# Local layers: lower bound of the squared norms on ScalarE, rotation products written head by head

**Trace summary.** How to read it: one execution, slowest core, us unless ns; L and a number is a source line. 1 busy time by engine, 2 the same in 40 slices (tenths; PEclk the granted TensorE clock), 3 DMA queues, 4 the chain that set the end, 5 groups by cost and what they waited for, 6 DMA issues and landing times. The chain is left out here.

```text
span 3283.8 us, 137108 instructions
## 1 busy us (share of the span) xinstructions
PE 3147.2 (96%) x59429; PEld 1952.0 (59%) x59460; DVE 3025.6 (92%) x3353; ACT 2388.2 (73%) x4288; POOL 2630.8 (80%) x1408
## 2 busy tenths in 40 slices
PE   7997999999999999999999999999999999998997
PEld 4554666656666666666566665666566666654554
DVE  6888999999999999999999999999999999965888
ACT  6875577767777777777677776777777777767896
POOL 1228988988898888898898988899888888863667
PEclk9998999999999999999999999999999999998998
DMA  3001433434433444334334334443344343340000
GB/s 98 2 1 59 125 113 118 123 118 124 124 118 118 126 125 123 118 118 131 115 119 126 116 116 122 131 124 118 114 129 124 113 124 118 118 156 1 2 11 18
DMA packets 229229, 336.46 MB, mean 102 GB/s; under 512 B 39062, under 2 KB 151060, under 8 KB 228244
## 3 DMA queue, kind: packets, MB, share of 16 engines
q1 hardware_dynamic: 228628, 327.68, 33.0%
HBM read 124.14 MB, written 102.76 MB: 69 GB/s over the span
## 5 line engine op out<-in xcount | busy, mean ns | idle before, releaser
L829 PE MATMUL psum<-w_qkv,f_xs 128*128 128x512 f32 x2304 | 1050.1, 602 | 3.6 <-DVE f_times_sin L1246 2.0
L1428 POOL TENSOR_TENSOR f_rotated<-f_times_cos,f_times_sin 128x1024 f32<-128x1024 f32 x384 | 908.1, 2365 | 9.4 <-DVE f_times_sin L1246 9.3
L829 PEld LDWEIGHTS psum<-w_qkv,f_xs 128*128 128x128 f32 x2304 | 433.8, 192 | 520.9 <-issue 512.0
L1436 POOL TENSOR_TENSOR f_rotated<-f_rotated,f_rnorm 128x1024 f32<-128x1024 f32 x384 | 725.0, 1905 | 9.5 <-ACT f_rnorm L1064 9.5
L1073 ACT COPY f_qkT<-psum 128x1024 f32<-128x1024 f32 x384 | 370.6, 1015 | 381.3 <-PE psum L841 381.1
L1420 POOL TENSOR_TENSOR f_probs<-f_probs,f_rowsum 128x1024 f32<-128x1024 f32 x192 | 365.1, 1902 | 280.1 <-DVE f_rowsum L1287 277.2
L1053 ACT ACTIVATE f_squares<-psum 128x1024 f32<-128x1024 f32 x384 | 393.1, 1024 | 192.5 <-PE psum L829 187.9
L1245 DVE TENSOR_TENSOR f_times_cos<-psum,rot 128x1024 f32<-128x1024 f32 x384 | 465.8, 1213 | 56.9 <-ACT f_squares L1053 56.2
L1246 DVE TENSOR_TENSOR f_times_sin<-psum,rot 128x1024 f32<-128x1024 f32 x384 | 464.4, 1209 | 0.0
L1253 DVE TENSOR_REDUCE f_sumsq<-f_squares 128x16 f32<-128x1024 f32 x384 | 454.2, 1183 | 0.5 <-issue 0.5
L1414 POOL TENSOR_TENSOR f_probs<-f_probs,f_negmax 128x1024 f32<-128x1024 f32 x192 | 365.8, 1905 | 1.1 <-DVE f_negmax L1278 1.1
(11 more groups left out here) (178 smaller groups left out, 5278.4 us busy)
## 6 DMA issues: line engine op xcount, KB each, us to landing
f_v_moved<-f_v SPq DMA_DIRECT2D x768, 128.0 KB
turned_blocks<-w_qkv SPq DMA_DIRECT2D x192, 512.0 KB, 2.6
f_probsT<-turned_blocks SPq DMA_DIRECT2D x768, 128.0 KB
w_qkv<-in_l_wqkv SPq DMA_DIRECT2D x18, 512.0 KB, 3.9
w_o<-in_l_wo SPq DMA_DIRECT2D x6, 512.0 KB, 4.8
w_qkv<-in_ctxT SPq DMA_DIRECT2D x1, 2048.0 KB, 8.2
w<-in_l_w SPq DMA_DIRECT2D x6, 341.0 KB
out<-x_f_result SPq DMA_DIRECT2D x7, 256.0 KB, 2.2
```

The lines of the kernel that those rows point to most:

```text
L829: mm = pe.matmul(pairs[i][:, j * BANK:(j + 1) * BANK], xs[g % 2][:, u % GB, :], w_qkv[:, part * INNER + j * BANK:part * INNER + (j + 1) * ...
L1428: pool.tensor_tensor(rotated[u % 2][:, part].rearrange("p h (s d) -> p s h d", s=2), halves(times_cos[part][:, :]), halves(times_sin[part] ...
L1436: pool.tensor_tensor(rt, rt, rnorm[u % 2][:, part * H:(part + 1) * H].unsqueeze(2).broadcast_to([P, H, HD]), ALU.mult).then_inc(normalised ...
```

**Timings so far.**

| what | value |
|---|---|
| time, median of three runs | 3280.01 us (3269.23 to 3285.22) |
| profiled execution: span | 3283.8 us |
| TensorE busy | 3147.2 us (96%) |
| VectorE busy | 3025.6 us (92%) |
| GpSimd busy | 2630.8 us (80%) |
| ScalarE busy | 2388.2 us (73%) |

**Reference program.**

```python
def l2norm(t):
    return t / jnp.maximum(jnp.linalg.norm(t, axis=-1, keepdims=True), 1e-12)

def attn_layer(x, Wqkv, qs, ksc, Wo):
    qkv = x @ Wqkv
    q, k, v = jnp.split(qkv, 3, -1)
    ...
    q = l2norm(q) * qs
    k = l2norm(k) * ksc
    freqs, scale = rotary_tables(n)
    cos, sin = (jnp.cos(freqs), jnp.sin(freqs))
    q = q * cos * scale + rotate_half(q) * sin * scale
    inv = 1.0 / scale
    k = k * cos * inv + rotate_half(k) * sin * inv
    out = local_attention(q, k, v)
    ...
    return out @ Wo
```

**Patch.** The clamp on VectorE goes. ScalarE computes relu(s - 1e-24) and then the logarithm of that plus 1e-24, which is the same lower bound, with two constants that GpSimd sets at the start. The two rotation products are written head by head (head, half, 32 numbers) rather than halves first, and GpSimd adds them as flat rows.

```diff
+        norm_floor, under_floor = sb("norm_floor", [P, 1]), sb("under_floor", [P, 1])
...
-                act.wait_ge(eps_made, 1)
+                act.wait_ge(eps_made, 3)
...
             halves = lambda t: t.rearrange("p (s h d) -> p s h d", s=2, h=H)
+            by_half = lambda t: t.rearrange("p (h s d) -> p s h d", s=2, h=H)
...
                 def reciprocal_norms(u):
                     exp_tables()
-                    act.wait_ge(clamped, u + 1)
+                    act.wait_ge(summed[0], u + 1)
+                    act.wait_ge(summed[1], u + 1)
...
-                    act.activation(rnorm[u % 2][:, :], sumsq[u % 2][:, :], ACT.Ln).then_inc(norm_logged, 1)
+                    act.activation(rnorm[u % 2][:, :], sumsq[u % 2][:, :], ACT.Relu, bias=under_floor[:, 0:1]).then_inc(clamped, 1)
+                    act.wait_ge(clamped, u + 1)
+                    act.activation(rnorm[u % 2][:, :], rnorm[u % 2][:, :], ACT.Ln, bias=norm_floor[:, 0:1]).then_inc(norm_logged, 1)
...
-                    dve.tensor_tensor(halves(times_cos[part][:, :]), halves(taken), table(0), ALU.mult)
-                    dve.tensor_tensor(halves(times_sin[part][:, :]), halves(taken)[:, ::-1], table(1), ALU.mult).then_inc(producted[part], 1)
+                    dve.tensor_tensor(by_half(times_cos[part][:, :]), halves(taken), table(0), ALU.mult)
+                    dve.tensor_tensor(by_half(times_sin[part][:, :]), halves(taken)[:, ::-1], table(1), ALU.mult).then_inc(producted[part], 1)
...
-                @each(UNITS)
-                def clamp_norms(u):
-                    dve.wait_ge(summed[0], u + 1)
-                    dve.wait_ge(summed[1], u + 1)
-                    dve.tensor_scalar(sumsq[u % 2][:, :], sumsq[u % 2][:, :], NORM_EPS2, None, ALU.max).then_inc(clamped, 1)
...
-                    clamp_norms(step)
...
-                    pool.tensor_tensor(rotated[u % 2][:, part].rearrange("p h (s d) -> p s h d", s=2),
-                                       halves(times_cos[part][:, :]), halves(times_sin[part][:, :]), ALU.add).then_inc(rotations[part], 1)
+                    pool.tensor_tensor(rotated[u % 2][:, part].rearrange("p h d -> p (h d)"),
+                                       times_cos[part][:, :], times_sin[part][:, :], ALU.add).then_inc(rotations[part], 1)
...
+            pool.memset(norm_floor[:, :], NORM_EPS2).then_inc(eps_made, 1)
+            pool.memset(under_floor[:, :], -NORM_EPS2).then_inc(eps_made, 1)
```

More of the change, by code:

```diff
@@ L1337, in dve @@
                 sum_squares(0, 1)
-                clamp_norms(0)
                 products(1, 0)
@@ L1343, in dve @@
                 sum_squares(1, 1)
-                clamp_norms(1)
                 for step in range(2, UNITS):
```

**Estimate beforehand.** TensorE was taken to bound the local layers, VectorE close behind. VectorE's load falls by 7%, GpSimd's by another 6%; about a third of the 65 us ceiling, 22 us, comes back: 3258 us, range 3226 to 3286.

**After the run.** The edit hardly moved the run time (-0.45%).

| what | before | after |
|---|---|---|
| median of 18 runs | 3282.5 us (3269.23 to 3289.53) | 3267.39 us (3252.12 to 3279.09) |
| ratio, 95% interval | | 0.9955 (0.994 to 0.9969) |
| profiled execution: span | 3283.8 us | 3265.0 us |
| VectorE busy | 3025.6 us (92%) | 2886.4 us (88%) |
| ScalarE busy | 2388.2 us (73%) | 2458.3 us (75%) |

What follows compares the result with a forecast made beforehand.

Steps and rivals of the forecast that it cites:

- ceiling of 65: Local layers: only TensorE's 40 idle us and some short stalls could come back, estimated at about 65 us.
- two terms of relief: Local layers: VectorE loses about 0.95 us a unit, 180 us over 192 units; GpSimd's sums give 0.9 us a unit back.
- second term of the relief: GpSimd's rotation sums: written straight, two a unit take 1.9 us each instead of 2366 ns, giving 0.9 us back.
- strongest way to the other side: VectorE's four products a unit: strided writes cost 25%, adding 1.2 us; about 3310 us; slower by over 0.5% had 0.07.
- ScalarE's price: ScalarE in the local layers: one more activation of 32 columns a row, about 0.23 us and a semaphore.

**Why the prediction was right in its range, and where steps missed.**

The forecast was 3258 us with a range of 3226 to 3286, a gain of 22 us; measured were 3267.39 us and a ratio of 0.9955 (0.994 to 0.9969), a gain of 15. A gain of over 0.5% had the largest chance, 0.56; the measured 0.45% falls in the class below it, which had 0.37, with an interval that reaches into both.

The main cause of the outcome: the change takes 0.73 us a unit from VectorE, 139 us in all (busy 3025.6 to 2886.4), and VectorE wasn't the bound. In 2600 us of the local layers VectorE became busy for 131 us less (2510.78 to 2379.51), and its wait for ScalarE's squares, which wait for TensorE's projections, grew by 130 us (46.6 to 177.0). TensorE, busy for 2560 of those 2600 us, is the first bound, with GpSimd's loop just behind it. What came back is mainly what VectorE's load had held up, about 11 us when executions of like granted clock are compared: with 983 ns of other work put in the old place, which nothing waits for, the kernel took 3279.54 us, a ratio to before of 1.0007 (0.999 to 1.0023).

That the forecast came this near is luck in part. The 22 us were a third of a ceiling of 65, a share that was chosen and not worked out from the waits. Of the two terms of relief that stood behind it, VectorE's was 180 us and measured 139, and GpSimd's, 0.9 us a unit, measured nothing.

Point by point:

- That TensorE bounds the local layers and VectorE stands close behind was right as far as it went, and incomplete. GpSimd's loop was not counted among the bounds. With half of the output projection left out, an estimated 175 us of TensorE's work, the changed kernel fell by only 29 us, to 3238.0 us, and the chain of waits, followed back from the last instruction, was GpSimd's for 54% of the span, with 26% of time in which an engine waited for nothing that the profile shows. With GpSimd's sum made shorter instead, that chain was TensorE's for 84%. With both it was 3217.66 us, GpSimd's for 48% again, so even both together leave a loop of about the old length, in which TensorE waits for the mixing's inputs. These pass from VectorE's row sums over GpSimd, VectorE's transpose and two transfers; which of those steps holds the rest stays open.
- That the lower bound was long because it waits for GpSimd was right. It took 924 ns in the mean before, and 189 of its 192 instructions ended 35 to 44 ns after GpSimd's rotation sum. In a kernel with a shorter sum one began 0.04 us after another GpSimd instruction and lasted 1.89 us, until that one ended; the shortest took 170 ns. The Trainium skill, page "SBUF — State Buffer", section "Who interferes with whom", has the rule for it: a tensor_scalar between tiles in SBUF can take the pair of ports that VectorE shares with GpSimd, a lock for a whole instruction, while a tensor_reduce never does. These traces agree: a tensor_reduce put in the lower bound's place, beside the same GpSimd sums, took 974 to 1009 ns in all of its 190 instructions.
- That VectorE would lose 0.95 us a unit, 180 us in all, was too much. Its busy time fell by 139 us, 0.73 us a unit: the instruction's recorded length was taken for what its engine gets back, though its record shared 0.08 us with each neighbour's where it was looked at. The rest of the difference stays open.
- The step that missed altogether is the second term of the relief: that two sums a unit written straight would take 1.9 us instead of 2.37 and give GpSimd 0.9 us back. They gave nothing. The flat sum took 2363 ns against 2366, and with the layout alone the kernel took 3277.01 us, a ratio of 0.9995 (0.9982 to 1.0009). The product that was taken for the price (1904 ns) differs from the sum in more than its output: its second operand is 16 numbers broadcast. With such an operand the flat sum took 1902 ns, so the sum is long for its second full operand. The Trainium skill, page "GPSIMD Engine Reference", section "Elementwise — side-by-side cycle accounting", puts down the cost of a tensor_tensor there to its two inputs taking turns at the read port. The 2363 ns with two full inputs, whatever the output's layout, agree with that; that the 16 broadcast numbers are shorter because they take fewer such turns is a reading that no run here shows.
- What that step is worth: the kernel whose sum really was 0.46 us shorter took 3256.59 us, 11 us below the changed kernel (8 at like clock), close to the 3258 that were forecast for a GpSimd relieved by as much. As the forecast was a chosen share, this closeness proves little.
- That VectorE's writes by head would cost nothing was right: the cosine product took 1212 ns with the layout alone and 1213 before. So the strongest way to the other side, 25% on four products, did not come about.
- ScalarE's price was too low: one activation of 0.23 us was expected. The new one took 317 ns and the logarithm grew from 229 to 321 ns, and both now take a bias from a tile: 0.41 us a unit by their lengths. The Trainium skill, page "ScalarE: Activation LUTs", section "What ACT_TABLE_LOAD costs", states that each such operand adds about 93 ns; the logarithm's 92 agree. The added 0.41 us cost no time that shows, as ScalarE no longer waits for the lower bound (46.0 us in the 2600 before).

**What to carry to other kernels.**

Read what the relieved engine will wait for next before adding up what it no longer does: here 131 us of busy time became 130 us of waiting for squares behind a full TensorE. A second loop can stand close behind the first, here within one per cent, and not show until the first is cut. A cheap run that leaves work out on the supposed bound tells more about it than busy shares do. To price an instruction from a neighbour's row, match the kinds of its operands (full or broadcast, bias from a tile or none) before its layout.

**What the runs showed of the hardware.**

- A VectorE tensor_scalar of 32 numbers a row, between tiles in SBUF, took from 170 to 1896 ns. In the kernel before, 189 of 192 ended 35 to 44 ns after a GpSimd sum that was under way; the same held for 190 of 192 where that sum was shorter, 46 of them behind another GpSimd instruction. A tensor_reduce in the same place stayed within 974 to 1009 ns, and the rotation's products before, which read one operand from PSUM, within 1204 to 1226 ns.
- What the place of such a tiny instruction is worth depends on what else bounds the loop: 15 us between the two whole kernels. With half of TensorE's output projection left out and GpSimd's sum shortened, the kernel with it on VectorE took 3262.37 us and the one with it on ScalarE 3217.66 us.
- An opening stretch of unchanged code ran at a granted clock of 0.66 in one execution and 1.00 in another (20 to 40 us of the span) and moved the local layers' first projection by 8.9 us. It did not go with the kernel: with the two products laid out head by head and nothing else changed, it opened at 1.00. The shift is nearly as large as the whole change, so effects of half a per cent need many runs or runs compared at like clock.
